# The time-step chain of a state-space layer, computed block by block instead of in whole-tensor steps

## The chip, the cores and the metric

One NeuronCore of a Trainium2 chip runs the whole program; the other cores are idle. The metric is device time in microseconds (us) of one execution. The engines are TensorE (PE in the profile, PEld for its weight loads), VectorE (DVE), ScalarE (ACT), GpSimd (POOL) and SyncE (SP), which issues the DMAs. Each runs its own instruction queue in order, and they meet only through semaphores.

## What is computed

Four layers work on 4 images of 32x32 positions and 192 channels. Only layer 0 is touched. It is a two-dimensional state-space layer: after a projection to 384 channels, a 3x3 depthwise convolution and SiLU give `u`, and then, for four orders of the 1024 positions (rows, columns, each forwards and backwards):

```python
x_dbl = u @ W_x                                   # 384 -> 12 + 16 + 16 columns
dt = x_dbl[..., :DT_RANK]
B_mat = x_dbl[..., DT_RANK:DT_RANK + D_STATE]
C_mat = x_dbl[..., DT_RANK + D_STATE:]
dt = jax.nn.softplus(dt @ W_dt + b_dt)            # the time step, 384 channels
A = -jnp.exp(A_log)
log_dA = jnp.einsum('bld,dn->bldn', dt, A)
dB_u = jnp.einsum('bld,bln->bldn', dt, B_mat) * u[..., None]
log_decay = jnp.cumsum(log_dA, axis=1)
decay = jnp.exp(log_decay)
h = decay * jnp.cumsum(dB_u / (decay + 1e-12), axis=1)
y = jnp.einsum('bldn,bln->bld', h, C_mat)
```

Softplus is computed as max(x, 0) + log(1 + exp(-|x|)), where the logarithm is replaced by a short polynomial for exp(-|x|) below 2^-8.

## The kernel before, in words

The images are handled one after another in a loop on every engine. Channels lie on the partitions: 384 channels are three blocks `d` of 128, and a block's 1024 positions are the free dimension, so that a PSUM tile of one block takes two banks (`banks(first)` in the code). One matmul instruction makes 512 positions and shows as two MATMUL records (passes) in the trace.

An image is cut into eight stages. Between two stages stands `stage_end` (L305 to L310): every engine drains, raises `stage_done`, and waits until all five have.

The stage that the change touches first makes `u`. Block 0 is convolved by VectorE, block 1 by TensorE with diagonal weights (L996, into banks 6 and 7), block 2 by VectorE, GpSimd and ScalarE together (L509 makes products, L387 adds them, L731 joins the halves). ScalarE then takes SiLU of blocks 0, 1, 2 (L524). Behind that stands the time-step chain. TensorE waits for all of `u` (L997), makes dt's 12 rank rows (L999) and the 32 rows of B and C (L1000), waits for the copy of the rank rows (L526), and multiplies them by W_dt for all three blocks (L1003). ScalarE waits for all three and runs softplus over the whole 3072 columns (L460 to L475): |x| with the bias (L468, three instructions), exp(-|x|) (L472), a helper e/3 - 1/2 for the polynomial (L473), max(x, 0) (L468 again), log(1 + e) (L475). VectorE finishes it in five instructions over 3072 columns (L714 the mask, L715 and L716 the polynomial, L719 the replacement, L720 the sum). VectorE also copies the rows of B and C out of PSUM (L734), and SP stores them to `bc_rows` in HBM (L325). Then comes the stage's barrier.

The next stage is the loop over 48 units, a unit being one block and one of the 16 states. Its fill: ScalarE places each block's dt in PSUM, once in row order and once turned (`place`, L537 to L542), and VectorE makes the running sums `S` of dt in the four orders, 12 scans (L744). GpSimd multiplies dt by u (`drive_input`, L397) and by a row of B (`numerator`, L407), which SP fetches from `bc_rows` broadcast to 128 partitions (L331, later L337). Per unit ScalarE makes the decays (`decays`, L550), the division by the decay as a sigmoid (`weights`, L569), and the turned numerator (`turn`, L558); GpSimd multiplies the four weights by the numerator (L424); VectorE scans the states (L767) and multiplies by C (L752); TensorE adds up the four orders and the states (L960, the helper of all matmuls).

The order of instructions on each engine is written out by hand:

```python
                place(0)
                place(1)
                weights(0)
                turn(0)
                place(2)
                weights(1)
                act.wait_ge(dt_placed, b * (3 * DB) + 3 * DB)
                decays(0, 0)
                for u in range(UNITS):
                    decays(u, 1)
                    if u + 2 < UNITS:
                        weights(u + 2)
                    if u + 1 < UNITS:
                        decays(u + 1, 0)
                        turn(u + 1)
```

Of the kernel before, what the change touches and what calls it, by code (L numbers as in the profile page):

```python
# [57 lines left out]
ACT_STEPS, DVE_STEPS, STAGES = 7, 81, 8  # L58


def build(nc, x, win, conv0, small0, alog0, wx, wdt, wout, dw1, small1, w0, b0, w1, ke,
          win3, conv3, small3, wz3, wout3, wdt3, ident, group, tri, out, bc_rows):
    with ExitStack() as ctx:
# [18 lines left out]
        MHALF = sb("MHALF", [128, 1])  # L82
        EPS5 = sb("EPS5", [128, 1])
# [34 lines left out]
        WDT = area(43520, DI, RANK)  # L118
        WX = area(43904, DB * (RANK + 2 * NS)).rearrange("p (d n) -> p d n", d=DB)
# [195 lines left out]
        def _(sp):  # L315
            for to, of in WEIGHTS:
                sp.dma_start(whole(to), whole(of)).then_inc(weights_in, 16)
            with sp.Fori(0, NB) as b:
# [9 lines left out]
                stage_end(sp, b, 1)  # L328
# [19 lines left out]
                for n in range(3, STAGES):  # L348
                    stage_end(sp, b, n)
# [7 lines left out]
        def _(pool):  # L357
            nc.gpsimd.memset(ONES[:, :], 1.0).then_inc(consts_ready, 1)
            nc.gpsimd.memset(GCOL[:, :], GUARD).then_inc(consts_ready, 1)
            nc.gpsimd.memset(MHALF[:, :], -0.5).then_inc(consts_ready, 1)  # L360
# [11 lines left out]
            pool.wait_ge(consts_ready, 9)  # L372
            for d in range(DB):
                nc.gpsimd.tensor_scalar(SKIP[:, d, :], IDENT[:, :], D4[:, d:d + 1], None, ALU.mult).then_inc(consts_ready, 1)
            with pool.Fori(0, NB) as b:
# [72 lines left out]
                for n in range(7, STAGES + 1):  # L448
                    stage_end(pool, b, n)

        @block.scalar
        def _(act):
            act.wait_ge(weights_in, 16 * len(WEIGHTS))
            act.wait_ge(consts_ready, 5)
            nc.scalar.activation(A0[:, :], A0[:, :], ACT.Exp).then_inc(a_exp_done, 1)
            nc.scalar.activation(A3[:, :], SMALL3[:, 8:20], ACT.Exp).then_inc(a_exp_done, 1)
            with act.Fori(0, NB) as b:
# [129 lines left out]
                stage_end(act, b, 2)  # L587
# [71 lines left out]
        def _(dve):  # L659
# [7 lines left out]
            dve.wait_ge(consts_ready, 9)  # L667
            with dve.Fori(0, NB) as b:
# [105 lines left out]
                stage_end(dve, b, 2)  # L774
# [43 lines left out]
                stage_end(dve, b, 3)  # L818
# [41 lines left out]
                stage_end(dve, b, 5)  # L860
# [74 lines left out]
                stage_end(dve, b, 7)  # L935
# [17 lines left out]
        def _(pe):  # L953
            pe.wait_ge(weights_in, 16 * len(WEIGHTS))
            pe.wait_ge(consts_ready, 9 + DB)

            pe.drain().then_inc(prod_used, 2)
            with pe.Fori(0, NB) as b:
# [77 lines left out]
                stage_end(pe, b, 2)  # L1036
# [68 lines left out]
                stage_end(pe, b, 4)  # L1105
# [11 lines left out]
                stage_end(pe, b, 5)  # L1117
# [33 lines left out]
                stage_end(pe, b, 6)  # L1151
# [47 lines left out]
                stage_end(pe, b, 7)  # L1199
# [93 lines left out]
```

## Time and profile before

| what | us |
|---|---|
| median of 3 runs | 4626.84 |
| the runs | 4623.81 to 4630.54 |
| the profiled execution | 4622.04 |
| its span | 4620.1 |
| TensorE busy in it | 3638.1 |
| VectorE | 3278.9 |
| ScalarE | 2925.9 |
| GpSimd | 2819.5 |

The page gives the busy time of each engine over the span, and the chain of work that ended last, followed back from the end. The shares of busy time are means over stages that have different limits, so the stage of the change is read by the windows of its own stretch, and the change itself in the timeline, where the bracket behind an instruction says how long its engine had stood idle and whose instruction ended that.

### The profile page before, as it was taken

The numbers are of one execution on the slowest core, as the hardware profiler recorded it, in microseconds if no ns is written. First come the engines' busy times: TensorE is split into PE (matmuls) and PEld (weight loads), VectorE is DVE, ScalarE is ACT, GpSimd is POOL, SyncE is SP. The second block draws the span as 40 slices with busy tenths as digits, with TensorE's granted clock in tenths as the row PEclk, the third lists the DMA queues.
The fourth block names the chain that finished last, engine by engine and source line by source line (L and its number), as shares of the span: only waits on it lengthen the run. The fifth ranks groups of instructions, "written<-read, shape, count | busy, mean of one in ns | idle before, by whom it ended". The sixth has DMA issues, their size and how long they took to land.

```text
span 4620.1 us, 30614 instructions
## 1 busy us (share of the span) xinstructions
PE 3638.1 (79%) x8528; PEld 1524.4 (33%) x8528; DVE 3278.9 (71%) x2096; ACT 2925.9 (63%) x2035; POOL 2819.5 (61%) x1400
## 2 busy tenths in 40 slices
PE   3888888889478888888937888888884888888888
PEld 1333333345133333334413333333441333333344
DVE  5988876176598888617659888761765988876176
ACT  4999963054499996305449999640534999964053
POOL 3999994120299999512039999941203999984120
PEclk7999998889699999989969999998996999999899
DMA  1222220000122222000012222200001222220000
GB/s 44 82 91 91 91 92 2 0 0 0 35 87 90 90 90 89 12 0 0 0 43 82 91 91 91 91 2 0 0 7 37 82 91 91 91 93 0 0 0 7
DMA packets 63255, 229.04 MB, mean 50 GB/s; under 512 B 8657, under 2 KB 9473, under 8 KB 61537
## 3 DMA queue, kind: packets, MB, share of 16 engines
q1 hardware_dynamic: 63072, 226.91, 14.6%
q8 instruction: 78, 1.28, 0.1%
q14 instruction: 105, 0.85, 0.1%
HBM read 223.21 MB, written 3.67 MB: 49 GB/s over the span
## 4 chain that ended last, share of the span: by engine, by line
PE 36%; POOL 35%; issue 14%; DVE 10%; ACT 3%; DMA 1%; DVEq 1%; POOLq 1%; SPq 0%; ACTq 0%
PE PS L960 35%; POOL ARENA L424 26%; POOL ARENA L407 9%; DVE PS L705 2%; DVE ARENA L744 2%; DMA STREAM<-in_x 1%; PE PS L1176 1%; DVE ST L676 1%; DVE ARENA L931 1%; DVEq L308 1%; DVE ARENA L888 0%; DVE ARENA L705 0%; DVE PS L703 0%; DVE ARENA L719 0%; DVE ARENA L692 0%
## 5 line engine op out<-in xcount | busy, mean ns | idle before, releaser
L960 PE MATMUL PS<-ARENA,IDENT 128*128 128x512 f32 x3872 | 1808.5, 608 | 621.0 <-DVE ARENA L767 342.3
L767 DVE TENSOR_TENSOR_SCAN ARENA<-PS,ARENA 128x1024 f32<-128x1024 f32 x768 | 1749.8, 2285 | 221.9 <-POOL ARENA L424 209.5
L424 POOL TENSOR_TENSOR ARENA<-ARENA 128x1024 f32<-128x1024 f32 x768 | 1800.5, 2432 | 35.2 <-ACT ARENA L558 33.6
L960 PE MATMUL PS<-ARENA 128*128 128x512 f32 (+8 forms) x3360 | 1383.4, 572 | 111.0 <-DVE ARENA L931 27.8
L960 PEld LDWEIGHTS PS<-ARENA,IDENT 128*128 128x128 f32 x3872 | 696.1, 190 | 1732.4 <-issue 680.3
L960 PEld LDWEIGHTS PS<-ARENA 128*128 128x128 f32 (+5 forms) x3360 | 600.4, 184 | 883.5 <-issue 767.7
L569 ACT ACTIVATE ARENA<-ARENA,GCOL,A 128x2048 f32<-128x2048 f32 x384 | 783.7, 2088 | 2.4
L387 POOL TENSOR_TENSOR ARENA<-ARENA 96x1024 f32<-96x1024 f32 (+1 forms) x136 | 324.4, 2385 | 449.6 <-ACT ARENA L509 439.0
L558 ACT ACTIVATE ARENA<-ARENA 128x1024 f32<-128x1024 f32 x192 | 385.7, 2009 | 0.0
L645 ACT ACTIVATE ARENA<-ARENA,A 128x4608 f32<-128x4608 f32 x48 | 197.7, 4135 | 177.7 <-PE PS L960 177.4
L550 ACT ACTIVATE PS<-STREAM,A 128x1024 f32<-128x1024 f32 x192 | 214.4, 1116 | 130.1 <-DVE ARENA L767 122.5
L447 POOL COPY ARENA<-ARENA 128x1024 f32<-128x1024 f32 x36 | 59.8, 1674 | 336.3 <-PE PS L1176 278.3
L752 DVE TENSOR_TENSOR ARENA<-PS,ARENA 128x1024 f32<-128x1024 f32 x192 | 231.0, 1203 | 30.3 <-PE PS L960 29.6
L931 DVE TENSOR_TENSOR ARENA<-ARENA 128x4608 f32<-128x4608 f32 x48 | 244.0, 5083 | 0.0
L569 ACT ACT_TABLE_LOAD x188 | 241.2, 1283 | 3.4
L550 ACT ACT_TABLE_LOAD x188 | 241.2, 1283 | 3.4
L407 POOL TENSOR_TENSOR ARENA<-ARENA 128x1024 f32<-128x1024 f32 x96 | 233.5, 2432 | 6.7 <-DMA ARENA<-bc_rows 6.7
L407 POOL TENSOR_TENSOR ARENA<-ARENA,STREAM 128x1024 f32<-128x1024 f32 x96 | 233.9, 2436 | 0.0
L550 ACT ACTIVATE PS<-ARENA,A 128x1024 f32<-128x1024 f32 x192 | 214.7, 1118 | 20.3 <-DVE ARENA L767 18.1
L479 ACT ACTIVATE GV<-GV,EPS 96x2 f32<-96x2 f32 x16 | 4.7, 295 | 315.8 <-DVE GV L688 315.8
L833 DVE SCALAR_TENSOR_TENSOR PS<-ARENA,DW,PS 96x1024 f32<-96x1024 f32 x160 | 191.0, 1279 | 0.0
L812 DVE TENSOR_TENSOR STREAM<-STREAM,PS 96x1024 f32<-96x1024 f32 x16 | 19.1, 1215 | 238.5 <-PE PS L960 238.5
(125 smaller groups left out, 2469.1 us busy)
## 6 DMA issues: line engine op xcount, KB each, us to landing
ARENA<-bc_rows SPq DMA_DIRECT2D x288, 512.0 KB, 4.5
STREAM<-bc_rows SPq DMA_DIRECT2D x96, 512.0 KB, 3.5
STREAM<-in_x SPq DMA_DIRECT2D x8, 768.0 KB, 5.7
ARENA<-in_w SPq DMA_DIRECT2D x8, 576.0 KB, 8.5
ARENA<-in_ke SPq DMA_DIRECT2D x4, 1008.0 KB, 12.6
out_x<-STREAM SPq DMA_DIRECT2D x4, 768.0 KB, 4.3
ARENA<-in_wout SPq DMA_DIRECT2D x8, 288.0 KB, 10.1
ARENA<-in_win SPq DMA_DIRECT2D x4, 480.0 KB, 13.9
```

Of the source, the lines that this page charges most:

```text
L387: nc.gpsimd.tensor_tensor(to, to, slots[:, i % 2, :], ALU.add).then_inc(prod_used, 1)
L407: nc.gpsimd.tensor_tensor(NUM[:, u % 2, :], DTU[:, u // NS, :], BS[u % 2], ALU.mult).then_inc(num_ready, 1)
L424: nc.gpsimd.tensor_tensor(slot, slot, by, ALU.mult).then_inc(drive_ready, 1)
L550: nc.scalar.activation(banks(2 * c), (DT, DTT)[c][:, u // NS, :], ACT.Exp, scale=A0[:, u:u + 1]).then_inc(decay_ready, 1)
L558: nc.scalar.activation(grid(NUMT[:, u % 2, :]), turned(NUM[:, u % 2, :]), ACT.Copy).then_inc(num_turned, 1)
L569: nc.scalar.activation(to.rearrange("p k t -> p (k t)"), s.rearrange("p k t -> p (k t)"), ACT.Sigmoid, bias=GCOL[:, 0:1], scale=A0[:, u:u ...
L645: nc.scalar.activation(EE[n % 3], DIFF, ACT.Exp, scale=A3[:, j + 3 * k:j + 3 * k + 1]).then_inc(e_ready, 1)
L752: v.tensor_tensor(CM[:, u % 2, :], banks(4), CS[:, u % 2, :], ALU.mult).then_inc(cm_ready, 1)
L767: v.tensor_tensor_scan(w, a, w, 0.0, ALU.mult, ALU.add).then_inc(h_ready, 1)
L833: ins = v.scalar_tensor_tensor(out, view, w, acc, ALU.mult, ALU.add)
L931: v.tensor_tensor(EE[n % 3], EE[n % 3], GT, ALU.mult).then_inc(m_ready, 1)
L960: return nc.tensor.matmul(to, w, x, start=start, stop=stop)
```

## The change

**W_x by blocks.** SiLU now takes the blocks in the order 0, 2, 1. W_x is laid out as one 64-column weight (the 12 rank columns at 0, B and C at 32), so that TensorE needs 6 matmul instructions instead of 12, two for each block of `u` as soon as that block is there. The convolution of block 1 goes to banks 2 and 3, and banks 6 and 7 take the product.

**The bias** of dt becomes a 13th row of W_dt, against a row of ones that GpSimd writes beside the rank rows (a memset of 13x1024 in each image).

**Softplus by blocks.** W_dt signals each block. ScalarE takes |x|, exp, a square and the logarithm for block 0, then block 1, then block 2, with one table set, loaded right behind SiLU. The square carries the polynomial, so that VectorE needs one instruction for it; max(x, 0) is taken by VectorE from PSUM in the instruction that makes the sum. Both engines work on different blocks at the same time.

**No barrier** stands between this stage and the running sums: GpSimd's `drive_input(d)` and ScalarE's `place(d)` wait for `dt_ready` of their block, SP goes on to the rows of B as soon as the store has landed. The weights' places in the arena move so that nothing overlaps.

The core of the diff (stage numbers and line numbers of later stages follow, and are left out):

```diff
-        WDT = area(43520, DI, RANK)
-        WX = area(43904, DB * (RANK + 2 * NS)).rearrange("p (d n) -> p d n", d=DB)
+        WDT = area(39936, DI, RANK + 1)
+        WX = area(40320, DB * 64).rearrange("p (d n) -> p d n", d=DB)
...
-        SPA = [area(21504 + i * 3072, 3072) for i in range(5)]
-        DTR = area(37888, T, RANK)
-        BCF = area(38912, T, 2 * NS)
+        SPE, SPL, SPT, SPM = (area(21504 + i * 3072, 3 * T).rearrange("p (d t) -> p d t", d=DB) for i in range(4))
+        DTR = area(33792, T, RANK + 1)
+        BCF = ARENA[32:32 + 2 * NS, 38912:38912 + T]
...
                 sp.wait_ge(bc_stored, b * 16 + 16)
                 settle(sp)
-                stage_end(sp, b, 1)
...
                 nc.gpsimd.memset(PADX[:, :, :, :], 0.0).then_inc(pads_clear, 1)
+                nc.gpsimd.memset(DTR, 1.0).then_inc(ones_row, 1)
...
-                stage_end(pool, b, 1)
                 def drive_input(d):
+                    pool.wait_ge(dt_ready, b * DB + (d + 1))
                     nc.gpsimd.tensor_tensor(DTU[:, d, :], DT[:, d, :], U[:, d, :], ALU.mult).then_inc(dtu_ready, 1)
...
-                for i in range(DB):
+                for i in (0, 2, 1):
...
-                    src = banks(6) if i == 1 else U[:, i, :]
+                    src = banks(2) if i == 1 else U[:, i, :]
                     nc.scalar.activation(U[:, i, :], src, ACT.Silu, bias=SMALL0[:, 0, i:i + 1]).then_inc(u_ready, 1)
+                nc.scalar.preload_act_table_set("natural_log_exp_and_others")
                 act.wait_ge(dtr_ready, b + 1)
-                nc.scalar.activation(DTR, banks(6, 2, RANK), ACT.Copy).then_inc(dtr_copied, 1)
-                act.wait_ge(dtp_ready, b + 1)
-                softplus([banks(2), banks(4), banks(6)], SMALL0[:, 1, :], SPA, softplus_exps, softplus_logs)
-
-                stage_end(act, b, 1)
+                act.wait_ge(ones_row, b + 1)
+                nc.scalar.activation(DTR[0:RANK, :], banks(6, 2, RANK), ACT.Copy).then_inc(dtr_copied, 1)
+
+                for d in range(DB):
+                    act.wait_ge(dtp_ready, b * DB + (d + 1))
+                    nc.scalar.activation(SPE[:, d, :], banks(2 + 2 * d), ACT.Abs).then_inc(sp_abs, 1)
+                    act.wait_ge(sp_abs, b * DB + (d + 1))
+                    nc.scalar.activation(SPE[:, d, :], SPE[:, d, :], ACT.Exp, scale=-1.0).then_inc(sp_exp, 1)
+                    act.wait_ge(sp_exp, b * DB + (d + 1))
+                    nc.scalar.activation(SPT[:, d, :], SPE[:, d, :], ACT.Square, bias=MROOT[:, 0:1],
+                                         scale=1.0 / ROOT3).then_inc(sp_square, 1)
+                    nc.scalar.activation(SPL[:, d, :], SPE[:, d, :], ACT.Ln, bias=1.0).then_inc(sp_log, 1)
...
                     row, col = banks(PLACES[d][0]), banks(PLACES[d][1])
+                    act.wait_ge(dt_ready, b * DB + (d + 1))
...
+                    if d == 1:
+                        act.wait_ge(dt_ready, b * DB + DB)
...
-                dve.wait_ge(bc_ready, b + 1)
-                v.tensor_copy(BCF, banks(0, 2, 2 * NS)).then_inc(bc_kept, 1)
-                softplus(SPA, DT.rearrange("p d t -> p (d t)"), softplus_exps, softplus_logs).then_inc(dt_ready, 1)
-                stage_end(dve, b, 1)
+                dve.wait_ge(dtr_ready, b + 1)
+                v.tensor_copy(BCF, PS[32:32 + 2 * NS, 6:8, :].rearrange("p a n -> p (a n)")).then_inc(bc_kept, 1)
+                for d in range(DB):
+                    dve.wait_ge(sp_exp, b * DB + (d + 1))
+                    v.tensor_scalar(SPM[:, d, :], SPE[:, d, :], 2.0 ** -8, None, ALU.is_lt)
+                    dve.wait_ge(sp_square, b * DB + (d + 1))
+                    st.done(v.scalar_tensor_tensor(SPT[:, d, :], SPT[:, d, :], 0.8125, SPE[:, d, :], ALU.add, ALU.mult))
+                    dve.wait_ge(sp_log, b * DB + (d + 1))
+                    settle(dve)
+                    st.done(v.copy_predicated(SPL[:, d, :], SPM[:, d, :].bitcast(U32), SPT[:, d, :]))
+                    v.scalar_tensor_tensor(DT[:, d, :], banks(2 + 2 * d), 0.0, SPL[:, d, :], ALU.max, ALU.add).then_inc(dt_ready, 1)
...
-                diagonal_conv(6, 128, DIAG0[:, 0], PADX[:, 1], range(9), 3).then_inc(pe_conv_done[0], 1)
-                pe.wait_ge(u_ready, b * DB + DB)
+                diagonal_conv(2, 128, DIAG0[:, 0], PADX[:, 1], range(9), 3).then_inc(pe_conv_done[0], 1)
                 pe.wait_ge(step_weights_in, b * 32 + 32)
-                project(6, RANK, lambda i: WX[:, i, 0:RANK], lambda i, h: cols(U[:, i, :], h), DB).then_inc(dtr_ready, 1)
-                project(0, 2 * NS, lambda i: WX[:, i, RANK:RANK + 2 * NS], lambda i, h: cols(U[:, i, :], h), DB).then_inc(bc_ready, 1)
+                for n, i in enumerate((0, 2, 1)):
+                    pe.wait_ge(u_ready, b * DB + (n + 1))
+                    for h in range(2):
+                        ins = mm(PS[0:64, 6 + h, :], WX[:, i, :], cols(U[:, i, :], h), n == 0, n == DB - 1)
+                ins.then_inc(dtr_ready, 1)
                 pe.wait_ge(dtr_copied, b + 1)
                 for d in range(DB):
-                    ins = project(2 + 2 * d, 128, lambda i: WDT[:, 128 * d:128 * d + 128], lambda i, h: cols(DTR, h), 1)
-                ins.then_inc(dtp_ready, 1)
-                stage_end(pe, b, 1)
+                    if d == DB - 1:
+                        pe.wait_ge(bc_kept, b + 1)
+                    project(2 + 2 * d, 128, lambda i: WDT[:, 128 * d:128 * d + 128], lambda i, h: cols(DTR, h), 1).then_inc(dtp_ready, 1)
```

How the queues read. ScalarE from the first instruction of softplus to the first `place`, before (L468 to L475 are softplus, L309 belongs to the barrier, L537 is `place`):

```order
L468 ACTIVATE ARENA<-PS,SMALL 128x1024 [waits dtp_ready]
L468 ACTIVATE ARENA<-PS,SMALL 128x1024 x2
L52 ISA
L472 ACT_TABLE_LOAD
L472 ACTIVATE ARENA<-ARENA 128x3072 [waits act_steps]
L52 REGISTER_ALU
L473 ACTIVATE ARENA<-ARENA,MHALF 128x3072 [waits act_steps]
L468 ACTIVATE ARENA<-PS,SMALL 128x1024 x3
L475 ACT_TABLE_LOAD
L475 ACTIVATE ARENA<-ARENA 128x3072
L309 ISA
L537 ACTIVATE PS<-ARENA 128x1024 [waits stage_done]
```

and after the change, from the SiLU of block 1 (L529) over the copy of the rank rows (L533) to the end of block 0's softplus:

```order
L529 ACTIVATE ARENA<-PS,SMALL 128x1024 [waits pe_conv_done0]
L530 ACT_TABLE_LOAD
L533 ACTIVATE ARENA<-PS 12x1024 [waits ones_row,dtr_ready]
L537 ACTIVATE ARENA<-PS 128x1024 [waits dtp_ready]
L539 ACTIVATE ARENA<-ARENA 128x1024 [waits sp_abs]
L541 ACTIVATE ARENA<-ARENA,MROOT 128x1024 [waits sp_exp]
L543 ACTIVATE ARENA<-ARENA 128x1024
```

The last four rows follow twice more, for blocks 1 and 2, and then `place`, which waits for a block's dt where it waited for all engines. Two table loads inside softplus have become one behind SiLU.

GpSimd at the start of the loop, before (L397 is `drive_input`, L407 `numerator`):

```order
L309 ISA [waits prod_used]
L397 TENSOR_TENSOR ARENA<-ARENA 128x1024 [waits stage_done]
L402 ISA
L403 ISA [waits dtu_ready]
L407 TENSOR_TENSOR ARENA<-ARENA 128x1024 [waits b_row0]
L397 TENSOR_TENSOR ARENA<-ARENA 128x1024 x2
```

and after (L402 and L412 are the same two):

```order
L402 TENSOR_TENSOR ARENA<-ARENA 128x1024 [waits dt_ready]
L408 ISA [waits dtu_ready]
L412 TENSOR_TENSOR ARENA<-ARENA 128x1024 [waits b_row0]
L401 REGISTER_ALU
L402 TENSOR_TENSOR ARENA<-ARENA 128x1024 [waits dt_ready]
L401 REGISTER_ALU
L402 TENSOR_TENSOR ARENA<-ARENA 128x1024 [waits dt_ready]
```

The same instructions stand in the same order, but the first three may now start while VectorE still works on softplus. VectorE after the change (L753 the mask, L755 the polynomial, L758 the replacement, L759 the sum of block 0, and then the mask of block 1):

```order
L753 TENSOR_SCALAR ARENA<-ARENA 128x1024 [waits sp_exp]
L755 SCALAR_TENSOR_TENSOR ARENA<-ARENA 128x1024 [waits sp_square]
L53 REGISTER_ALU
L758 COPY_PREDICATED ARENA<-ARENA 128x1024 [waits dve_steps,sp_log]
L53 REGISTER_ALU
L759 SCALAR_TENSOR_TENSOR ARENA<-PS,ARENA 128x1024 [waits dve_steps]
L752 REGISTER_ALU
L753 TENSOR_SCALAR ARENA<-ARENA 128x1024 [waits sp_exp]
```

Four instructions of 1024 columns for each block stand in place of five of 3072 for all, and the running sums follow behind the third block.

## Rows read from the trace of the kernel before

**Rows 1.** The page, the chain that ended last, by engine.
```profile
PE 36%; POOL 35%; issue 14%; DVE 10%; ACT 3%; DMA 1%; DVEq 1%; POOLq 1%; SPq 0%; ACTq 0%
```

**Rows 2.** Busy time by stretch: PE, PEld, DVE, ACT, POOL, PE clock, DMA, GB/s.
```profile
92.40:676.40 584.00, 453.55 (x973) 175.46 (x973) 517.52 (x255) 527.84 (x343) 563.22 (x244) 0.97 0.25 87
67.00:122.00 55.00, 0.06 (x1) 0.06 (x1) 43.87 (x19) 44.16 (x30) 27.52 (x12) 0.50 0.16 57
```

**Rows 3.** Timeline, image 0, 119 to 152 us: start, length, instructions [idle before].
```profile
119.62 8.80 DVE L767 TENSOR_TENSOR_SCAN ARENA<-PS,ARENA 128x1024 f32<-128x1024 f32 x4
...
130.75 9.31 POOL L424 TENSOR_TENSOR ARENA<-ARENA 128x1024 f32<-128x1024 f32 x4 [8.41 <-ACT ARENA L558]
...
140.03 2.36 POOL L407 TENSOR_TENSOR ARENA<-ARENA,STREAM 128x1024 f32<-128x1024 f32 x1
...
145.37 8.85 PE L960 MATMUL PS<-ARENA,IDENT 128*128 128x512 f32 x20 [1.39 <-DVE ARENA L752]
```

**Rows 4.** Timeline, image 0, 36 to 94 us: the time-step chain.
```profile
36.28 9.68 POOL L387 TENSOR_TENSOR ARENA<-ARENA 128x1024 f32<-128x1024 f32 x4 [16.93 <-ACT ARENA L509]
...
46.05 1.23 DVE L731 TENSOR_TENSOR ARENA<-PS,ARENA 128x1024 f32<-128x1024 f32 x1 [1.85 <-POOLq L389]
48.40 1.11 ACT L524 ACTIVATE ARENA<-PS,SMALL 128x1024 f32<-128x1024 f32 x1 [3.67 <-PE PS L960]
49.41 1.14 ACT L524 ACTIVATE ARENA<-ARENA,SMALL 128x1024 f32<-128x1024 f32 x1
...
50.68 15.81 PE L960 MATMUL PS<-ARENA 128*12 128x512 f32 x36 [2.32 <-ACT ARENA L524]
...
56.03 1.01 ACT L526 ACTIVATE ARENA<-PS 12x1024 f32<-12x1024 f32 x1 [5.48 <-PE PS L960]
...
66.53 3.12 ACT L468 ACTIVATE ARENA<-PS,SMALL 128x1024 f32<-128x1024 f32 x3 [9.48 <-PE PS L960]
...
70.96 2.76 ACT L472 ACTIVATE ARENA<-ARENA 128x3072 f32<-128x3072 f32 x1
73.76 2.85 ACT L473 ACTIVATE ARENA<-ARENA,MHALF 128x3072 f32<-128x3072 f32 x1
...
76.64 1.76 DVE L714 TENSOR_SCALAR ARENA<-ARENA 128x3072 f32<-128x3072 f32 x1 [14.25 <-ACT ARENA L473]
...
85.25 3.55 DVE L719 COPY_PREDICATED ARENA<-ARENA 128x3072 f32<-128x3072 uint32 x1 [0.18 <-DVE ARENA L716]
88.83 3.36 DVE L720 TENSOR_TENSOR ARENA<-ARENA 128x3072 f32<-128x3072 f32 x1
...
92.36 1.03 ACT L537 ACTIVATE PS<-ARENA 128x1024 f32<-128x1024 f32 x1 [8.68 <-DVEq L308]
...
93.42 4.47 DVE L744 TENSOR_TENSOR_SCAN ARENA<-PS,ARENA 128x1024 f32<-128x1024 f32 x2 [1.23 <-ACT PS L537]
```

**Rows 5.** VectorE and GpSimd at one time, layer 3, image 0; L892 in all images.
```profile
963.02 2.35 POOL L387 TENSOR_TENSOR ARENA<-ARENA 128x1024 f32<-128x1024 f32 x1
964.83 1.63 DVE L892 SCALAR_TENSOR_TENSOR ARENA<-ARENA,IDENT 128x1024 f32<-128x1024 f32 x1
965.45 3.22 POOL L387 TENSOR_TENSOR ARENA<-ARENA 128x1024 f32<-128x1024 f32 x1
...
L892 DVE SCALAR_TENSOR_TENSOR ARENA<-ARENA,IDENT x12: 1224/1226/1641, 964.8 to 4440.7; 128x1024 f32<-128x1024 f32 x12
```

**Rows 6.** Softplus's first instruction in images 1, 2, 3; and image 1 by stretch.
```profile
1226.24 3.12 ACT L468 ACTIVATE ARENA<-PS,SMALL 128x1024 f32<-128x1024 f32 x3 [12.42 <-PE PS L960]
...
2377.18 3.12 ACT L468 ACTIVATE ARENA<-PS,SMALL 128x1024 f32<-128x1024 f32 x3 [9.48 <-PE PS L960]
...
3530.24 3.12 ACT L468 ACTIVATE ARENA<-PS,SMALL 128x1024 f32<-128x1024 f32 x3 [12.42 <-PE PS L960]
...
1219.00:1226.00 7.00, 7.00 (x10) 2.29 (x8) 0.17 (x1) 0.00 (x0) 0.00 (x0) 0.58 0.09 19
```

**Rows 7.** DMA, from issue to landing of a row of B (L331).
```profile
DMA to landing us min/median/max: 3.8/4.4/5.0
```

More of the change, by code:

```diff
@@ L28 @@
 GUARD = 27.631021115928547
+ROOT3 = 3.0 ** 0.5
 TAPS2 = [(y, x) for y in range(3) for x in range(3) if (y, x) not in ((0, 0), (2, 2))]
@@ L82, in build @@
         MHALF = sb("MHALF", [128, 1])
+        MROOT = sb("MROOT", [128, 1])
         EPS5 = sb("EPS5", [128, 1])
@@ L226, in build @@
         dtr_ready = sem("dtr_ready")
-        bc_ready = sem("bc_ready")
         dtr_copied = sem("dtr_copied")
         dtp_ready = sem("dtp_ready")
-        softplus_exps = sem("softplus_exps")
-        softplus_logs = sem("softplus_logs")
+        ones_row = sem("ones_row")
+        sp_abs = sem("sp_abs")
+        sp_exp = sem("sp_exp")
+        sp_square = sem("sp_square")
+        sp_log = sem("sp_log")
         softplus_exps3 = sem("softplus_exps3")
@@ L347, in _ @@
                     sp.dma_start(to, whole(of)).then_inc(late_weights_in, 16)
-                for n in range(3, STAGES):
+                for n in range(2, STAGES):
                     stage_end(sp, b, n)
@@ L360, in _ @@
             nc.gpsimd.memset(MHALF[:, :], -0.5).then_inc(consts_ready, 1)
+            nc.gpsimd.memset(MROOT[:, :], -0.25 * ROOT3).then_inc(consts_ready, 1)
             nc.gpsimd.memset(EPS5[:, :], 1e-5).then_inc(consts_ready, 1)
@@ L371, in _ @@
             pool.wait_ge(weights_in, 16 * len(WEIGHTS))
-            pool.wait_ge(consts_ready, 9)
+            pool.wait_ge(consts_ready, 10)
             for d in range(DB):
@@ L438, in _ @@
                 nc.gpsimd.memset(PAD3[:, :, :, :], 0.0).then_inc(pads_clear, 1)
+                stage_end(pool, b, 4)
+                add_products(XC[:, 2, :], PROD3, 4, PRODUCTS - 8, 8, pool_conv_done[2])
                 stage_end(pool, b, 5)
-                add_products(XC[:, 2, :], PROD3, 4, PRODUCTS - 8, 8, pool_conv_done[2])
-                stage_end(pool, b, 6)
                 for j in range(HD):
@@ L447, in _ @@
                         nc.gpsimd.tensor_copy(grid(XJ[:, k - 1, :]), sequence(XC[:, j, :], k)).then_inc(xj_ready, 1)
-                for n in range(7, STAGES + 1):
+                for n in range(6, STAGES + 1):
                     stage_end(pool, b, n)
@@ L586, in _ @@
                         turn(u + 1)
-                stage_end(act, b, 2)
+                stage_end(act, b, 1)
                 square(0, SQ0, Y0)
@@ L604, in _ @@
                     nc.scalar.activation(G1[:, m, :], banks(4 + 2 * (m % 2)), ACT.Gelu, bias=B0[:, m:m + 1]).then_inc(gelu_done, 1)
+                stage_end(act, b, 3)
+                group_std(2)
                 stage_end(act, b, 4)
-                group_std(2)
-                stage_end(act, b, 5)
                 group_std(3)
@@ L666, in _ @@
                                     ALU.add).then_inc(consts_ready, 1)
-            dve.wait_ge(consts_ready, 9)
+            dve.wait_ge(consts_ready, 10)
             with dve.Fori(0, NB) as b:
@@ L773, in _ @@
                 keep(DB - 1)
-                stage_end(dve, b, 2)
+                stage_end(dve, b, 1)
                 def center(i, to, first, n, h):
@@ L817, in _ @@
                 residual(0)
-                stage_end(dve, b, 3)
+                stage_end(dve, b, 2)
                 dve.wait_ge(pads_clear, b * 4 + 2)
@@ L859, in _ @@
                 residual(2)
-                stage_end(dve, b, 5)
+                stage_end(dve, b, 4)
                 group_norm(3, [grid(XN[:, c, :]) for c in range(CB)])
@@ L934, in _ @@
                 collect(HEADS - 1)
-                stage_end(dve, b, 7)
+                stage_end(dve, b, 6)
                 for i in range(DB):
@@ L954, in _ @@
             pe.wait_ge(weights_in, 16 * len(WEIGHTS))
-            pe.wait_ge(consts_ready, 9 + DB)
+            pe.wait_ge(consts_ready, 10 + DB)
             pe.drain().then_inc(prod_used, 2)
@@ L1035, in _ @@
                 add_rows(UNITS - 1)
-                stage_end(pe, b, 2)
+                stage_end(pe, b, 1)
                 def half_sums(first, p, of, kb, h):
@@ L1104, in _ @@
                     ins.then_inc(layer_out[1], 1)
-                stage_end(pe, b, 4)
+                stage_end(pe, b, 3)
                 group_sums(2)
@@ L1116, in _ @@
                     ins.then_inc(layer_out[2], 1)
-                stage_end(pe, b, 5)
+                stage_end(pe, b, 4)
                 group_sums(3)
@@ L1150, in _ @@
                 pe.wait_ge(xbc_act, b * 11 + 11)
-                stage_end(pe, b, 6)
+                stage_end(pe, b, 5)
                 for s in range(SB):
@@ L1198, in _ @@
                 outputs(HEADS - 1)
-                stage_end(pe, b, 7)
+                stage_end(pe, b, 6)
                 for d in range(DB):
@@ L1238 @@
     h["alog0"] = rows(a["L0_conv_A_log"], 128).reshape(128, DB * NS)
-    h["wx"] = rows(a["L0_conv_W_x"], 128)
-    h["wdt"] = a["L0_conv_W_dt"]
+    wx = np.zeros((DI, 64), np.float32)
+    wx[:, :RANK], wx[:, 32:] = a["L0_conv_W_x"][:, :RANK], a["L0_conv_W_x"][:, RANK:]
+    h["wx"] = rows(wx, 128)
+    h["wdt"] = np.concatenate([a["L0_conv_W_dt"], a["L0_conv_b_dt"].reshape(1, -1)], 0)
     h["wout"] = rows(a["L0_conv_W_out"], 128)
```

24 lines of the change are left out of this document (12 added, 12 removed).

## The prediction, made before the changed kernel ran

> **What bounds the kernel now.** The chain that ended last is shared by TensorE (36%) and GpSimd (35%) [rows 1], but an image passes through stages with different limits, so the stretch around the change is what counts. The busy times show the loop of running sums, 584.00 us of the first image: GpSimd works 563.22 of them, ScalarE 527.84, VectorE 517.52, TensorE 453.55 [rows 2]. The reader should see that GpSimd has no room there. The timeline shows its pace: from 130.75 us on it runs without a gap, four products of 9.31 us and one numerator of 2.36 us for each unit, some 11.7 us [rows 3]. So the loop ends a fixed time after GpSimd's full run begins, and what comes ahead of that run shifts the whole image.
>
> What starts that run? GpSimd had idled for 8.41 us until ScalarE's turned numerator of unit 1 (L558). In ScalarE's queue that stands behind the decays of unit 0, which need the last running sum; VectorE's first state scan, right behind the sums, starts at 119.62, 11.1 us ahead of the run [rows 3]. The sums are 12 scans back to back from 93.42 [rows 4], a pitch of 2.18 us, and they wait for the last of dt. The time-step chain is thus bare: from the end of block 1's convolution, when its SiLU starts at 48.40, to the first scan at 93.42 pass 45.0 us [rows 4], in which hardly two engines work at once.
>
> **The change, step by step**, for image 0, with letters for the instructions of a block: M mask, S polynomial, C replacement, F sum.
>
> *W_x.* Block 2's half sums are joined by 47.28 (46.05 + 1.23), so its SiLU fits ahead of block 1's. Then TensorE goes from the convolution straight into W_x: 12 passes of 15.81/36 = 0.44 us [rows 4]. Blocks 0 and 2 are ready in time, block 1 at 49.5, needed for pass 9 at 51.9. The rank rows' copy starts at 48.40 + 5.28 = 53.68 instead of 56.03 and ends, 1.01 later, at 54.69.
>
> *W_dt.* Before, it stood behind the 12 passes of B and C, and ScalarE waited for all three blocks until 66.53 [rows 4]. Now block 0 needs 4 passes, 1.76 us, and about 0.2 for the two hand-overs (SiLU's end at 50.55 to the pass at 50.68 was 0.13). |x| of block 0 starts at 56.65: 9.9 us gained.
>
> *ScalarE.* |x| takes 3.12/3 = 1.04 us, exp between a third of 2.76 (0.92) and SiLU's 1.14, taken as 1.06, the square like SiLU 1.14 [rows 4]; with two self-waits of 0.04 (73.72 to 73.76) the square is done at 59.97. The logarithm, 1.06 again, ends at 61.0, beside S. A block's pitch is 4.3 us, so ScalarE is done with all three at 69.6 and the first `place` ends at 70.6.
>
> *VectorE, block 0.* S has two inputs in SBUF, like L892: 1.23 [rows 5]. C is 3.55/3 = 1.18, taken as 1.23 with its own start, 0.18 behind S; F reads PSUM like L731, 1.23 [rows 4]. That is 3.9, and dt of block 0 is there at **63.9**. The mask is 1.76/3 = 0.59, taken as 0.65. Were VectorE alone, blocks 1 and 2 would take 2 x 4.55 = 9.1 us, and dt would be complete at 73.0.
>
> *GpSimd beside it.* At 63.9 GpSimd may start block 0's `drive_input`, then `numerator` (its row of B has landed: copied by 55, and even two transfers of 5.0 [rows 7] end by 65), then block 1's `drive_input`. This is new: before, VectorE was through. The rows show what happens. An S-like L892 started at 964.83 beside a GpSimd product of 2.35 us begun at 963.02: it took 1.63 in place of 1.23, so it got going at 965.23, when that product ended, and the next product took 3.22 in place of 2.35 [rows 5]. One of the two stood still while the other ran. Now three GpSimd products of 2.35 fall among VectorE's M, S and C. In us from 63.9, if a waiting GpSimd goes first: M 0.65, drive 3.0, S 4.23, numerator 6.58, C 7.81, F 9.04, M 9.69, drive 12.04, S 13.27, C 14.68, F 15.91. If VectorE's next goes first: M 0.65, S 1.88, drive 4.23, C 5.46, numerator 7.81 (F beside it), M 8.46, S 9.69, drive 12.04, C 13.27, F 14.50. Each of the six hand-overs costs 0.14 less than the lengths say (965.23 against 965.37), so 15.07 or 13.66. The rows don't decide, so I take the middle, 14.4: dt is complete at **78.3**.
>
> The Trainium skill, page "SBUF — State Buffer", section "Who interferes with whom", says that a VectorE instruction with two SBUF inputs contends with a GpSimd instruction that reads SBUF, and that the one issued first holds the port for its whole length. The row of L892 agrees. By that rule GpSimd, which asks during M, goes ahead of S, and the sum below would be 4 x 0.7 = 2.7 us less.
>
> *The sums and the loop.* The first scan starts at 78.35, since its placed copy is there: 93.42 - 78.35 = 15.1 us. The scans read one input from PSUM and are not held up. ScalarE reaches its first sigmoids and decays no later than before, relative to the scans, so everything up to GpSimd's run follows with the scans, and the loop's own length stays.
>
> *Edits at nothing.* The table load (1.3 us, the gap from 69.65 to 70.96) lies behind SiLU while W_x runs until 53.7; without that cover it would cost 1.3. The memset of the ones precedes the first product, for which GpSimd idles 16.93 us [rows 4]. Fewer weights and the larger W_dt load change no wait. The barrier itself is small, 92.19 to 92.36; its 1.06 us of `place` ahead of the scan are in the sum.
>
> *The other images.* Ahead of softplus ScalarE waits 9.48 us for TensorE in images 0 and 2, but 12.42 in images 1 and 3 [rows 4, 6]. TensorE's granted clock had fallen there: over 1219 to 1226 it was 0.58, between its levels of 1.2 and 2.4 GHz (0.50 and 1.00) [rows 6]. That loss of 2.94 in two images goes too, since W_dt ends 8 us sooner after the convolution and its blocks 1 and 2 lie behind ScalarE.
>
> **Sum.** 4 x 15.1 + 2 x 2.94 = 66 us. From the profiled 4622.0 that gives 4556. This execution lies 4.8 us under the median 4626.8, so the median should become **4561 us**.
>
> **The rivals.**
>
> *No blocking* (0.2). VectorE and GpSimd don't hit each other, because GpSimd starts late or only a short part of a product holds the port. dt is complete at 73.0, the gain 4 x 20.4 + 5.9 = 87 us: 4539. For it: L892 is one pair at one place. Against it: two products stretch there as blocking wants.
>
> *The clock falls earlier* (0.14). TensorE at its lower level in W_x and in W_dt's first block costs up to 12 and 4 passes of another 0.44, 7 us an image: a gain of some 38 us, 4589; in W_dt alone 1.8 an image, 4568. For it: rows 6. Against it: its idle 2.32 us ahead of W_x [rows 4] goes.
>
> *The gain is lost at the loop's start* (0.03), because something else holds GpSimd's run, say a row of B. 4627. The rows of B are early, as worked out, so little speaks for it.
>
> *Slower* (0.03). TensorE enters the loop at the lower level: 0.50 from 67 to 122, yet 0.97 as a mean over the loop [rows 2], so it rises soon. A unit's 20 passes take 8.85 us at the high level [rows 3] and would take 17.7 at the low one, 6 more than GpSimd's 11.7. If the changed rhythm kept it low for three units an image longer than now, the gain of 16.5 an image would be gone; for ten units it is 4 x (60 - 16.5) = 174 us slower, 4801. Against it: the loop's work and order are the same, and the idle time ahead of it shrinks.
>
> **How the numbers follow.** The forecast has 0.6. The range goes from the first rival, less 3 us for the spread of the runs (4623.8 to 4630.5), to the second at half its cost with both orders' worst: **4536 to 4580**; about 0.15 is left out. Some 0.2% (9 us) is what a measurement of this kernel can tell from no change. Faster by more holds the first three cases, 0.94; within it 0.03; slower 0.03.
>
> **What would show it.** In the changed profile: the rank rows' copy 5.3 us after block 1's SiLU begins; |x| three us later; dt of block 0 at +15.5; C or S of blocks 1 and 2, and GpSimd's first products, longer than 1.3 and 2.4 us; the first scan 30 us after that SiLU (25 without blocking, 45 now); GpSimd's gapless run 37 us behind the first scan, as now. I am wrong if the scans come early but that run does not follow, or if the loop is longer than 584 us less the fill.

## The result, and the profile after

Over four runs each the changed kernel takes 4553.24 us (4549.92 to 4554.55), the kernel before beside it 4625.33 (4622.83 to 4630.54): a ratio of 0.9842 [0.9825, 0.9859], 72 us less. The forecast was 4561. The profiled execution took 4553.3, its span 4551.5 against 4620.1.

The chain that ended last, by engine, on the page after:

```profile
PE 36%; POOL 35%; issue 14%; DVE 11%; ACT 2%; DMA 1%; POOLq 1%; DVEq 0%; SPq 0%
```

It reads almost as before [rows 1], although 70 us are gone: the change is worth a per cent or two, and shares don't resolve that. The timeline does. After, image 0 from block 1's SiLU (48.48) to GpSimd's full run, and the start of the same stretch in image 1 (start, length, instructions, idle before):

```profile
48.48 1.11 ACT L529 ACTIVATE ARENA<-PS,SMALL 128x1024 f32<-128x1024 f32 x1
49.61 1.28 ACT L530 ACT_TABLE_LOAD   x1
53.77 1.01 ACT L533 ACTIVATE ARENA<-PS 12x1024 f32<-12x1024 f32 x1 [2.88 <-PE PS L983]
54.84 9.61 PE L983 MATMUL PS<-ARENA 13*128 13x512 f32 x12 [1.10 <-ACT ARENA L533]
57.65 1.02 ACT L537 ACTIVATE ARENA<-PS 128x1024 f32<-128x1024 f32 x1 [2.87 <-PE PS L983]
60.98 1.23 DVE L755 SCALAR_TENSOR_TENSOR ARENA<-ARENA 128x1024 f32<-128x1024 f32 x1 [0.49 <-ACT ARENA L541]
62.38 1.34 DVE L758 COPY_PREDICATED ARENA<-ARENA 128x1024 f32<-128x1024 uint32 x1 [0.18 <-DVE ARENA L755]
63.76 1.23 DVE L759 SCALAR_TENSOR_TENSOR ARENA<-PS,ARENA 128x1024 f32<-128x1024 f32 x1
64.90 0.69 DVE L753 TENSOR_SCALAR ARENA<-ARENA 128x1024 f32<-128x1024 f32 x1
65.07 2.73 POOL L402 TENSOR_TENSOR ARENA<-ARENA 128x1024 f32<-128x1024 f32 x1 [19.02 <-DVE ARENA L759]
65.50 3.38 DVE L755 SCALAR_TENSOR_TENSOR ARENA<-ARENA 128x1024 f32<-128x1024 f32 x1
67.96 3.12 POOL L412 TENSOR_TENSOR ARENA<-ARENA 128x1024 f32<-128x1024 f32 x1 [0.16 <-POOL ARENA L402]
69.05 3.28 DVE L758 COPY_PREDICATED ARENA<-ARENA 128x1024 f32<-128x1024 uint32 x1 [0.17 <-DVE ARENA L755]
72.37 1.23 DVE L759 SCALAR_TENSOR_TENSOR ARENA<-PS,ARENA 128x1024 f32<-128x1024 f32 x1
73.67 2.73 POOL L402 TENSOR_TENSOR ARENA<-ARENA 128x1024 f32<-128x1024 f32 x1 [2.59 <-DVE ARENA L759]
74.11 3.38 DVE L755 SCALAR_TENSOR_TENSOR ARENA<-ARENA 128x1024 f32<-128x1024 f32 x1
77.66 1.29 DVE L758 COPY_PREDICATED ARENA<-ARENA 128x1024 f32<-128x1024 uint32 x1 [0.18 <-DVE ARENA L755]
80.13 4.46 DVE L767 TENSOR_TENSOR_SCAN ARENA<-PS,ARENA 128x1024 f32<-128x1024 f32 x2
106.32 8.80 DVE L790 TENSOR_TENSOR_SCAN ARENA<-PS,ARENA 128x1024 f32<-128x1024 f32 x4
117.46 9.32 POOL L429 TENSOR_TENSOR ARENA<-ARENA 128x1024 f32<-128x1024 f32 x4 [11.51 <-ACT ARENA L574]
...
1184.41 1.11 ACT L529 ACTIVATE ARENA<-PS,SMALL 128x1024 f32<-128x1024 f32 x1
...
1192.88 1.02 ACT L537 ACTIVATE ARENA<-PS 128x1024 f32<-128x1024 f32 x1 [2.17 <-PE PS L983]
...
1215.35 4.46 DVE L767 TENSOR_TENSOR_SCAN ARENA<-PS,ARENA 128x1024 f32<-128x1024 f32 x2
```

Three things are to be seen. The chain from SiLU to the first scan takes 31.65 us instead of 45.02 [rows 4], since blocks overlap. GpSimd's full run starts at 117.46, 37.33 us behind the first scan, to the hundredth as before (130.75 against 93.42) [rows 3, 4]: the run was moved whole. And from 65 us on the polynomial L755 of blocks 1 and 2, and the replacement L758 of block 1, take 3.3 us where the same instructions of block 0 took 1.23 and 1.34. Each of these long records covers a GpSimd product that began before it, and GpSimd's second, 67.96, is stretched from 2.36 [rows 3] to 3.12: the pattern of [rows 5], three times.

Where is the rest of the time? I cut each image at block 1's SiLU, at the first running-sum scan, and at GpSimd's first 96x96 product behind the loop. Summed over the four images, in us of the profiled executions (the experiments are told below):

| kernel | start to SiLU | SiLU to first scan | scan to loop's end | end stages | TensorE busy in the end stages |
|---|---|---|---|---|---|
| before | 169.2 | 186.0 | 2331.8 | 1933.1 | 1637.0 |
| after | 167.1 | 124.4 | 2331.9 | 1928.2 | 1631.1 |
| e1 | 166.5 | 99.7 | 2332.4 | 1932.0 | 1637.5 |
| e2 | 166.0 | 103.9 | 2332.5 | 1924.0 | 1626.3 |
| e3 | 164.9 | 165.6 | 2333.1 | 1932.6 | 1634.1 |
| e4 | 165.7 | 137.9 | 2332.3 | 1923.7 | 1626.5 |
| e5 | 167.4 | 107.8 | 2332.8 | 1934.1 | 1637.4 |
| e6 | 165.4 | 134.7 | 2332.3 | 1935.8 | 1639.1 |
| e7 | 166.4 | 191.3 | 2332.0 | 1938.4 | 1641.6 |

The stretch of the change gave 61.6 of the 68.6 us by which the span fell. The loop is the same in all kernels within 1.3 us. Of the other 7.0 us, 4.9 fell in the end stages, whose instructions the change leaves as they are, and 2.1 ahead of SiLU. The end stages of image 0, before (columns: PE, PEld, DVE, ACT, POOL busy, PE clock, DMA share, GB/s):

```profile
676.39:1164.75 488.36, 413.54 (x1062) 189.63 (x1062) 262.16 (x233) 170.25 (x139) 123.17 (x91) 0.90 0.04 12
```

and after, with the loop and the stretch beside GpSimd:

```profile
64.90:80.13 15.23, 0.00 (x0) 0.00 (x0) 14.81 (x10) 11.88 (x11) 8.58 (x3) 0.50 0.20 69
80.13:663.08 582.95, 453.45 (x973) 175.24 (x973) 517.50 (x256) 520.98 (x338) 556.18 (x240) 0.97 0.24 83
663.08:1144.28 481.20, 405.68 (x1062) 186.90 (x1062) 261.74 (x233) 170.54 (x140) 123.20 (x90) 0.92 0.05 12
```

The same 1062 passes kept TensorE busy for 7.9 us less at a mean granted clock of 0.92 against 0.90; VectorE, ScalarE and GpSimd stayed within 0.5 us. One such place, the same eight passes before and after:

```profile
683.98 5.40 PE L960 MATMUL PS<-STREAM,WIN 96*128 96x512 f32 x8 [2.26 <-DVE STREAM L796]
```

```profile
670.74 3.70 PE L983 MATMUL PS<-STREAM,WIN 96*128 96x512 f32 x8 [2.33 <-DVE STREAM L819]
```

In the table the end stages less TensorE's busy time leave 294.5 to 298.5 us in all nine kernels, while TensorE's time runs from 1626.3 to 1641.6. So this scatter is TensorE's clock at the same work, seen in one profiled execution of each kernel. It does not go with the edits (e1 and e2, which differ by one barrier far ahead of it, lie 8.0 us apart), so below each edit is judged by its own stretch, and the total beside it.

### The profile page after: what moved, and what is told of

The parts are those of the page before. It is cut to its first block, busy times and chain, and to the rows that moved or that the text cites. A ratio compares the mean times of both kernels' runs of the same rounds, so it can differ in the third digit from the quotient of the medians.

```text
span 4551.5 us, 30487 instructions
## 1 busy us (share of the span) xinstructions
PE 3616.4 (79%) x8480; PEld 1520.2 (33%) x8480; DVE 3295.0 (72%) x2124; ACT 2912.2 (64%) x2043; POOL 2829.5 (62%) x1405
## 4 chain that ended last, share of the span: by engine, by line
PE 36%; POOL 35%; issue 14%; DVE 11%; ACT 2%; DMA 1%; POOLq 1%; DVEq 0%; SPq 0%
PE PS L983 35%; POOL ARENA L429 26%; POOL ARENA L412 9%; DVE ARENA L767 2%; DVE PS L721 2%; DMA STREAM<-in_x 1%; PE PS L1201 1%; DVE ARENA L755 1%; DVE ST L692 1%; DVE ARENA L954 1%; DVE ARENA L758 1%; DVE ARENA L911 0%; DVE ARENA L721 0%; DVE PS L719 0%; DVE ARENA L708 0%
## 5 line engine op out<-in xcount | busy, mean ns | idle before, releaser
L983 PE MATMUL PS<-ARENA 128*128 128x512 f32 (+6 forms) x3312 | 1368.4, 574 | 106.2 <-DVE ARENA L954 27.8
L983 PEld LDWEIGHTS PS<-ARENA 128*128 128x128 f32 (+4 forms) x3312 | 598.7, 186 | 863.9 <-issue 739.0
L412 POOL TENSOR_TENSOR ARENA<-ARENA 128x1024 f32<-128x1024 f32 x96 | 233.2, 2429 | 0.7 <-POOL ARENA L402 0.7
L412 POOL TENSOR_TENSOR ARENA<-ARENA,STREAM 128x1024 f32<-128x1024 f32 x96 | 230.4, 2400 | 0.0
```

The costliest lines, as they stand in the source:

```text
L412: nc.gpsimd.tensor_tensor(NUM[:, u % 2, :], DTU[:, u // NS, :], BS[u % 2], ALU.mult).then_inc(num_ready, 1)
L983: return nc.tensor.matmul(to, w, x, start=start, stop=stop)
```

## The experiments

My theory: the stretch is what the change shortens; GpSimd's three early products cost VectorE some 2 us each, and the barrier's removal is thereby a loss.

**e1: GpSimd's first products wait for all of dt.** On the changed kernel, in `drive_input`:

```
-pool.wait_ge(dt_ready, b * DB + (d + 1))
+pool.wait_ge(dt_ready, b * DB + DB)
```

> The changed kernel, but GpSimd's three drive products wait for the dt of all blocks, so that nothing of GpSimd runs beside VectorE's softplus. Theory (the port is held by one of the two): from the end of block 0's F, blocks 1 and 2 take 2 x 4.55 = 9.1 us instead of the 15.2 that the changed kernel shows (64.99 to 80.21), so the first scan comes 6.1 us sooner in each image, and GpSimd's later start is made up by the time of its full run (its first sigmoid product is not wanted before 6 us behind the scans): 4 x 6.1 = 24 us less than the changed kernel's 4553, 4529. Rival (the long S and C of blocks 1 and 2 have another cause, such as ScalarE's reads beside them): 4553 within 5. Rival (GpSimd's early start is worth something): over 4558.

4531.49 us (4529.87 to 4532.4), ratio to before 0.9795 [0.9782, 0.9809]. Timeline, image 0, from block 0's sum:

```profile
63.31 1.23 DVE L759 SCALAR_TENSOR_TENSOR ARENA<-PS,ARENA 128x1024 f32<-128x1024 f32 x1
...
65.05 1.22 DVE L755 SCALAR_TENSOR_TENSOR ARENA<-ARENA 128x1024 f32<-128x1024 f32 x1
66.45 1.36 DVE L758 COPY_PREDICATED ARENA<-ARENA 128x1024 f32<-128x1024 uint32 x1 [0.17 <-DVE ARENA L755]
...
73.53 4.46 DVE L767 TENSOR_TENSOR_SCAN ARENA<-PS,ARENA 128x1024 f32<-128x1024 f32 x2
73.69 2.36 POOL L402 TENSOR_TENSOR ARENA<-ARENA 128x1024 f32<-128x1024 f32 x1 [28.13 <-DVE ARENA L759]
```

All of block 1's and 2's instructions are short again. From the end of block 0's sum (64.54) to the scan pass 8.99 us, against 15.14 (64.99 to 80.13) in the changed kernel: 6.15 for three products, 2.05 each. The stretch falls by 24.7 us in four images, and the loop gives back no more than 0.5 (2332.4 against 2331.9), though GpSimd starts later. ScalarE's work beside VectorE is the same in both kernels, so the rival that blames its reads falls. So the products cost this, and starting them early bought at most that half microsecond.

**e2: the barrier is put back**, all else as changed. A semaphore `joined` that every engine raises and waits for, ahead of the running sums:

```
+def join(eng, b):
+    ...
+    eng.drain().then_inc(joined, 1)
+    eng.wait_ge(joined, b * 5 + 5)
+    ...
```

> The changed kernel with the five-engine barrier put back ahead of the running sums. Theory: the barrier costs 0.2 us and 1.0 us of place ahead of the first scan, but it also keeps GpSimd away from VectorE's softplus, worth 6.1 us an image: 4 x (1.2 - 6.1) = -20 us, 4533, so the barrier's removal alone was a loss. Rival (the barrier's removal is a gain by itself): 4553 + 4 x 1.2 = 4558 or more.

4528.77 us (4527.39 to 4533.78), 0.9794 [0.978, 0.9807]. Timeline, image 0:

```profile
71.13 1.23 DVE L771 SCALAR_TENSOR_TENSOR ARENA<-PS,ARENA 128x1024 f32<-128x1024 f32 x1
72.52 1.03 ACT L563 ACTIVATE PS<-ARENA 128x1024 f32<-128x1024 f32 x1 [4.00 <-DVEq L321]
73.58 4.47 DVE L780 TENSOR_TENSOR_SCAN ARENA<-PS,ARENA 128x1024 f32<-128x1024 f32 x2 [1.23 <-ACT PS L563]
```

The barrier shows as the 1.23 us in which VectorE waits for `place`. Over four images it costs 4.2 us against e1 and saves 20.5 against the changed kernel. So of the change's parts, taking away the barrier was a loss, by what it let GpSimd start. e2's median is 2.7 us under e1's, with ranges that overlap; in the profiled executions e2's end stages are 8.0 us shorter (table), which outweighs the barrier's 4.2.

**e3: W_x by blocks alone**, on the kernel before, with its 64 columns of weights, its banks, and softplus as it was:

```
...
+for n, i in enumerate((0, 2, 1)):
+    pe.wait_ge(u_ready, b * DB + (n + 1))
+    for h in range(2):
+        ins = mm(PS[0:64, 6 + h, :], WX[:, i, :], cols(U[:, i, :], h), n == 0, n == DB - 1)
...
```

> The kernel before with W_x by blocks alone (SiLU in the order 0, 2, 1, one 64-column weight, 6 instructions for 12); softplus over all 3072 columns and the barrier as before. Theory: the rank rows' copy 2.35 us sooner and W_dt no longer behind 12 passes of B and C, 5.2 us: 7.5 us an image with the clock as before, 4625 - 30 = 4595. Rival (TensorE's clock falls in W_dt as it does in the changed kernel, 9.6 us for 12 passes instead of 5.2, and ScalarE waits for all of them): 4625 - 4 x 3.1 - what images 1 and 3 lose already, some 4610.

4596.01 us (4593.7 to 4598.4), 0.9935 [0.9922, 0.9949]. Timeline, image 0:

```profile
54.73 9.27 PE L959 MATMUL PS<-ARENA 12*128 12x512 f32 x12 [1.10 <-ACT ARENA L525]
64.04 3.12 ACT L467 ACTIVATE ARENA<-PS,SMALL 128x1024 f32<-128x1024 f32 x3 [9.36 <-PE PS L959]
...
90.93 4.47 DVE L743 TENSOR_TENSOR_SCAN ARENA<-PS,ARENA 128x1024 f32<-128x1024 f32 x2 [1.23 <-ACT PS L536]
```

The total, 28.5 us down, looks like the theory's 30; the stretch says otherwise. It fell by 20.4 us, between theory and rival: softplus starts 2.49 us earlier than [rows 4] (64.04 against 66.53), where the passes alone would have given more, because the 12 passes of W_dt now take 9.27 us, 0.77 each in place of 0.44, at a granted clock of 0.57 (over 54.73 to 64.00) where it was 1.00 before (50.68 to 66.49). The profiled spans differ by 24.0 us, of which 4.3 lie ahead of SiLU; the other 4.5 us of the total are how far the two profiled executions lie from their medians.

**e4: e1 without the overlap of ScalarE and VectorE.** VectorE starts on block 0 when ScalarE is through with all three:

```
+dve.wait_ge(sp_log, b * DB + DB)
 for d in range(DB):
```

> The kernel of the first run (GpSimd waits for all dt), in which VectorE also starts its part of softplus only when ScalarE has finished the logarithm of block 2, so the two engines work one after another. Theory: VectorE's part then starts at the end of the third logarithm (70.14 in the changed kernel) and not at the first square (60.98 less 0.7), and takes 3 x 4.55 = 13.7 us: the first scan 9.7 us later than in the first run, 4529 + 39 = 4568. Rival (VectorE is held by something else in this stretch): no change against the first run, 4529.

4562.94 us (4561.39 to 4565.04), 0.9866 [0.9851, 0.9881]. Timeline, image 0:

```profile
69.07 1.04 ACT L543 ACTIVATE ARENA<-ARENA 128x1024 f32<-128x1024 f32 x1
70.14 0.69 DVE L754 TENSOR_SCALAR ARENA<-ARENA 128x1024 f32<-128x1024 f32 x1 [14.55 <-ACT ARENA L543]
83.68 4.46 DVE L768 TENSOR_TENSOR_SCAN ARENA<-PS,ARENA 128x1024 f32<-128x1024 f32 x2
```

VectorE alone needs 13.5 us for three blocks, and here they stand behind ScalarE. The overlap is worth 137.9 - 99.7 = 38.2 us, the largest part. The profiled spans differ by only 29.0, since e4's end stages were 8.3 us shorter than e1's (table).

**e5 and e6: one product beside softplus, and five.** On the changed kernel. In e5 only block 0's `drive_input` goes ahead, and the numerator waits like the others; in e6 two more products follow it, whose results are used nowhere:

```
e5: +pool.wait_ge(dt_ready, b * DB + (DB if d else 1))
    ...
     drive_input(0)
    +pool.wait_ge(dt_ready, b * DB + DB)
     numerator(0)
e6: +for spare in (RING[:, 13, :], NUMT[:, 1, :]):
    +    nc.gpsimd.tensor_tensor(spare, DT[:, 0, :], U[:, 0, :], ALU.mult)
```

> The changed kernel, in which only block 0's drive product may run beside VectorE's softplus; the numerator and the other two drives wait for the dt of all blocks. Read by the time from block 1's SiLU to the first scan, summed over the four images: 99.7 us with no product beside softplus (first run), 124.4 with three (the changed kernel). Theory (each GpSimd product that meets a waiting S, C or M holds VectorE for most of its 2.35 us, some 2.05): 99.7 + 4 x 2.05 = 108. Rival (the loss comes from the numerator or from block 1's drive, by what they read): 100 or 116.

> The changed kernel with two more GpSimd products of the same shape, whose results nobody uses, between block 0's drive and the numerator. Theory (one at a time, the waiting engine next): from the end of block 0's F, M 0.6, drive 2.9, S 4.0, spare 6.2, C 7.4, spare 9.7 beside F, M 10.3, numerator 12.5, S 13.7, drive 16.0, C 17.2, F 18.4, less some 0.5 for the hand-overs: 2.8 us an image more than the changed kernel's 15.1, because one of the two falls beside F, which reads PSUM and is not held: 124.4 + 11 = 136 us from SiLU to the scans in four images. Rival (every product costs 2.05, whatever it falls beside): 124.4 + 16 = 141. Rival (VectorE is not held): 124.

e5: 4541.83 us (4538.91 to 4543.79), 0.9828 [0.9812, 0.9845]; e6: 4569.7 (4569.11 to 4575.19), 0.9894 [0.9878, 0.9911]. The stretches are 107.8 and 134.7. Timeline of e5, image 0:

```profile
64.69 2.72 POOL L402 TENSOR_TENSOR ARENA<-ARENA 128x1024 f32<-128x1024 f32 x1 [18.49 <-DVE ARENA L760]
65.12 3.37 DVE L756 SCALAR_TENSOR_TENSOR ARENA<-ARENA 128x1024 f32<-128x1024 f32 x1
68.67 1.36 DVE L759 COPY_PREDICATED ARENA<-ARENA 128x1024 f32<-128x1024 uint32 x1 [0.17 <-DVE ARENA L756]
```

and of e6:

```profile
66.79 6.74 POOL L416 TENSOR_TENSOR ARENA<-ARENA 128x1024 f32<-128x1024 f32 x2
68.08 3.26 DVE L760 COPY_PREDICATED ARENA<-ARENA 128x1024 f32<-128x1024 uint32 x1 [0.17 <-DVE ARENA L757]
71.38 1.22 DVE L761 SCALAR_TENSOR_TENSOR ARENA<-PS,ARENA 128x1024 f32<-128x1024 f32 x1
72.52 1.56 DVE L755 TENSOR_SCALAR ARENA<-ARENA 128x1024 f32<-128x1024 f32 x1
```

No product costs 99.7, one 107.8, three 124.4: 8.1 and 16.6, so 2.03 and 2.08 us a product and image. Five would make 141, and 134.7 came. The reason stands in the last two rows: the second spare product runs from 70.08 to 73.52 beside the sum L761, which reads PSUM and takes its usual 1.22, and then holds up block 2's mask L755, which has one input, in SBUF, and takes 1.56 for 0.69. So the price is not for GpSimd's being busy. Held up were the instructions with all their inputs in SBUF, the mask among them; the sum, with one input in PSUM, was not.

**e7: the barrier's removal alone**, on the kernel before; `drive_input` and `place` wait for dt instead:

```
-stage_end(dve, b, 1)
...
+pool.wait_ge(dt_ready, b + 1)
...
```

> The kernel before without the barrier ahead of the running sums: GpSimd's drives and ScalarE's place wait for dt, which VectorE still finishes for all 3072 columns at once; nothing else is changed. Theory: no GpSimd work can run beside softplus here, so nothing is lost, and the barrier's 0.17 us (92.19 to 92.36) go, less a semaphore's 0.1, while place still stands ahead of the scan: the time from SiLU to the scans falls by 0.1 us an image from 186.0 for four images, and the total stays within what can be told, 4625. Rival (the barrier as such was dear): some us less an image, 4615 or below.

4619.48 us (4614.21 to 4629.83), ratio 0.9996 [0.9986, 1.0005]: no difference that can be measured. Its profiled execution (4629.83) was the slowest of ten. There the stretch is 5.3 us longer, and not at the barrier: VectorE stands idle for 1.09 us ahead of the scan in place of 1.23 [rows 4]. Timeline, image 0:

```profile
49.59 20.23 PE L958 MATMUL PS<-ARENA 128*12 128x512 f32 x36 [2.32 <-ACT ARENA L523]
69.86 3.12 ACT L467 ACTIVATE ARENA<-PS,SMALL 128x1024 f32<-128x1024 f32 x3 [12.21 <-PE PS L958]
```

and busy time there, columns as above:

```profile
54.00:70.00 16.00, 15.83 (x30) 4.58 (x28) 1.21 (x1) 1.15 (x2) 0.00 (x0) 0.82 0.22 74
```

The 36 passes took 20.23 us for 15.81 [rows 4]. Over 54 to 70 us the mean granted clock was 0.82, where image 0 of the kernel before had 1.00 (50.68 to 66.49): it fell within the passes, as in images 1 and 3 of the kernel before. With softplus in one piece GpSimd cannot start early, so there is nothing to lose by the removal either.

**The pieces.** From before to after in the stretch: W_x by blocks -20.4 (e3), W_dt and softplus by blocks with one table set and no barrier -27.6 (e3 to e4), the overlap -38.2 (e4 to e1), GpSimd set free +24.7 (e1 to after). That they add up to the measured -61.6 shows nothing by itself, since each run is one step on the way from before to after; in another order the pieces could come out otherwise. The second piece holds several edits (one table set, fewer VectorE instructions, the bias in W_dt, no barrier) that no run takes apart. e1 and e2 beat both kernels, at about 4530 us. By the stretch e1 is the better by 4.2; their totals don't tell them apart.

## Why the prediction was right, and where not

*W_x and the table load.* Forecast: the rank rows' copy 5.28 us after block 1's SiLU. Measured: 5.29 (53.77). The table load ended at 50.89 behind TensorE's work, at no cost.

*W_dt.* |x| of block 0 was forecast 8.25 us after block 1's SiLU and came at 9.17, 8.47, 8.50 and 8.38. The sum took W_dt's passes at 0.44 us, and the 12 passes took 9.61 us in image 0. This is the second rival's cheap half: the clock did fall in W_dt in all four images (0.55, 0.60, 0.60 and 0.76 over the passes), but |x| waits only for the first four, so it cost 1.5 us over four images, where 1.8 an image was its bound.

*VectorE, block 0.* From |x| to dt 7.34 us, forecast 7.25; the replacement took 1.34, not 1.23.

*GpSimd beside it.* The mechanism held; the size missed, for I took the middle, 14.4, between two orders. From block 0's dt to the scan 15.14 us passed in image 0 and 15.13 or 15.14 in the others. At 65.07 GpSimd asked while the mask ran and went ahead of the polynomial, and at 67.96 again ahead of the replacement: the order "a waiting GpSimd goes first", forecast at 15.07. That is 0.7 an image, 2.8 us. The Trainium skill, page "SBUF — State Buffer", section "Who interferes with whom", has the one that issues first hold the shared port for its whole instruction; by that the 15.07 was to be taken, and the trace agrees with 15.14.

*The scan, GpSimd's run, the loop.* 37.33 us and 2331.9 against 2331.8: as forecast.

*The low clock of images 1 and 3.* The 2.94 us in each are gone (before 47.96 in the stretch; after 30.94 and 30.85, beside 30.96 in image 2).

*The sum.* 66 us were forecast for the stretch and 61.6 came; 1.5 (W_dt), 0.4 (block 0) and 2.8 (the order) make the difference. That the median still came out 8 us under the forecast has two other reasons. 7.0 us of the span fell outside the stretch, which the sum held constant; and the 4.8 us that the forecast added, because the profiled execution before lay that far under its median, did not come again (4553.3 profiled, 4553.24 median). So the closeness of the total is in part luck: the sum promised 4.7 us too much, and these two went 11.8 the other way.

*Rivals.* No blocking: e1 shows what it would have given (4531), and the long records that it did not hold. The gain was not lost at the loop's start, and the loop did not run at the lower clock (0.97, as before). What I did not weigh was the change's third part for itself: my own 14.4 against 9.1 said that freeing GpSimd costs 5.3 us an image and buys nothing where GpSimd's run follows the scans. It did, at 6.2.

## What to carry to other kernels

Before a barrier is taken away, look at what may then start, and whether it shares something with the engine that bounds the stretch: an early start of work that nobody waits for can cost more than the wait. Price an overlap instruction by instruction: here VectorE's instructions that read only SBUF were held up by GpSimd's products, the one-input mask too, and those with an input in PSUM were not. And judge an edit by the stretch that it changes; a total carries the clock of stages far from it, here up to 15 us of 4600.

## What the runs showed that was not expected

- TensorE's clock in the same passes differs from image to image and from one kernel's profiled execution to the next: W_dt's 12 passes took 9.61, 8.91, 8.92 and 7.04 us in the four images after. In the end stages it makes 15.3 us of TensorE's time between e2 and e7. What sets it off at one place and not at another stays open; no run here varied it by itself.
- `copy_predicated` is held up by GpSimd too, 3.28 us against 1.34, and so is the mask, a `tensor_scalar` with one input, 1.56 against 0.69 (e6). The record of a held instruction begins before it can work: 65.50 lies inside GpSimd's 65.07 to 67.80.
